# Attention output of a local-attention layer: value weights on two column halves, row sums taken elsewhere

### Which function is being tuned?

```python
qkv = shift_token(x) @ wqkv                    # q, k: l2 norm, scale, rotary
sim = einsum('bhwid,bhwjd->bhwij', bq, bk)     # 128 queries x 256 keys: own window and the one before
sim = where(mask, -big, sim)
attn = softmax(sim, axis=-1)
o = einsum('bhwij,bhwjd->bhwid', attn, bv)
x = x + o @ wo
h = layernorm(shift_token(x)) @ w1 + b1        # 256 -> 2 x 682
x = x + (a * gelu(g)) @ w2 + b2
```

### Which lines change?

The operands of the value product change places. The values (128 keys x 64) are the weights, and the turned probabilities move. For each window of keys, two neighbouring blocks of turned probabilities (256 columns) move at once. The two heads of a couple go to partitions 0 to 63 and 64 to 127 of the same bank, so the product comes out already turned, and the turning of the output is gone. The column of ones is gone: ScalarE's exponential writes the row sum as its accumulator output. GpSimd inverts the sums of a couple and spreads each over 64 columns, TensorE turns that tile (four blocks), ScalarE copies it, and VectorE scales the product with it. The split of the output goes couple by couple: ScalarE rounds, GpSimd subtracts. The steps at which the first sequence's wo product and normalization are placed move by up to one.

```diff
-        V = [R.sb(f"v{s}", [NT, LH, V1]) for s in two]
+        V = [R.sb(f"v{s}", [NT, LH, LD]) for s in two]
 # GpSimd
+def spread_inverses(j):
+    pool.wait_ge(*probs.at(t, 2 * j + 2))
+    nc.gpsimd.tensor_tensor(rden[j % COUPLE_BUFS][:], sums[j % COUPLE_BUFS][:], minus_one[:], ALU.pow)
+    hold(pool, K.pool_passed, *rd.now(t))
+    nc.gpsimd.tensor_copy(spread(j), rden[j % COUPLE_BUFS][:]... .broadcast_to([P, 2 * NT, LD]))
+def low_oT(j):
+    pool.wait_ge(*o_high.at(t, j + 1))
+    nc.gpsimd.tensor_tensor(OTL[s][:, k, :], OTF[s][:, k, :], plain(OT[s][:, k, :]), ALU.subtract)
 # VectorE
-                                nc.vector.tensor_tensor(OTL[s][:, k, :], ring.bank(name)[:], plain(OT[s][:, k, :]), ALU.subtract)
-                            if k >= VLAG:
-                                nc.vector.reciprocal(rden[u % RB][:], sums[:, :, LD])
-                                nc.vector.tensor_tensor(O[s][:, :, h * LD:(h + 1) * LD], sums[:, :, 0:LD], wide(rden...), ALU.mult)
+                            if k >= VLAG and k % 2:
+                                v.wait_ge(*ring.ready(t, ("o", j)))
+                                v.wait_ge(*ring.moved(t, ("r", j)))
+                                nc.vector.tensor_tensor(OTF[...], ring.bank(("o", j))[:], inverses(j), ALU.mult)
 # ScalarE
-                                    ins = nc.scalar.activation(x, x, ACT.Exp, bias=nmax[k % RB][:, w:w + 1], scale=-1.0)
+                                    ins = nc.scalar.activation(x, x, ACT.Exp, bias=nmax[k % RB][:, w:w + 1], scale=-1.0,
+                                                               accum_out=sums[k // 2 % COUPLE_BUFS][:, w, k % 2:k % 2 + 1])
+                            if VLAG <= k and k % 2 == 0:
+                                nc.scalar.activation(inverses((k - VLAG) // 2), ring.bank(name)[:], ACT.Copy)
+                            if k >= VLAG and k % 2:
+                                high_oT((k - VLAG) // 2)
 # TensorE
+                            if k >= VLAG and k % 2:
+                                for w in (0, 2, 1, 3):
+                                    n = 2 * P if w < NT - 1 else P
+                                    for u, part in zip(couple, (slice(0, LD), slice(LD, 2 * LD))):
+                                        mm = nc.tensor.matmul(bank[part, w * P:w * P + n], V[s][:, w, h, :],
+                                                              PT[u % TR][...][:, (2 * w + 1) * P:(2 * w + 1) * P + n],
+                                                              start=(w == 0), stop=(w == NT - 1))
-                                for w in range(NT):
-                                    for a in range(1 if w == 0 else 0, 2):
-                                        mm = nc.tensor.matmul(bank[:, w * V1:(w + 1) * V1], PT[u % TR][:, w, a, :], V[s][:, w - 1 + a, h, :], ...)
+                            if k >= VLAG and k % 2 == 0:
+                                pe.wait_ge(*rd_wide.at(t, j + 1))
+                                for w in range(NT):
+                                    mm = nc.tensor.transpose(bank[:, w * P:(w + 1) * P], inverses(j)[:, w * P:(w + 1) * P], K.ident[:])
-                            if k == OT_AT:
-                                turn_o(0)
-                        turn_o(1)
```

More of the change, by code:

```diff
@@ L1293, in layer_phase @@
     TURN_AT = {1: len(TILE_UNITS) - 2, 2: len(TILE_UNITS) - 1}
-    OT_AT, WO_AT, LATE_AT, NORM_AT, NT_AT = 12, 13, 15, 16, 18
+    WO_AT, LATE_AT, NORM_AT, NT_AT = 12, 14, 15, 17
     HIDDEN_PARTS = (0,), (1,), (2, 3), (4, 5)
-    U, V1 = len(HEAD_UNITS), LD + 1
+    U = len(HEAD_UNITS)
+    COUPLES, COUPLE_BUFS = U // 2, 4
     TLAG, PLAG, VLAG, RB, TR, TB = 2, 2, 4, 4, 3, 2
@@ L1320, in layer_phase @@
         SM, PT = ([R.sb(f"{n}{i}", [NT, 2, P]) for i in range(c)] for n, c in (("scores", RB), ("probsT", TR)))
-        nmax, rden = ([R.sb(f"{n}{i}", [NT]) for i in range(RB)] for n in ("nmax", "rden"))
+        nmax = [R.sb(f"nmax{i}", [NT]) for i in range(RB)]
+        sums, rden = ([R.sb(f"{n}{i}", [NT, 2]) for i in range(COUPLE_BUFS)] for n in ("sums", "rden"))
+        minus_one = R.sb("minus_one", [NT, 2])
         halves = [R.sb(f"halves{s}", [NT, 2, 6]) for s in two]
@@ L1333, in layer_phase @@
         QKR = [R.rounded(f"qkT{s}", [2 * PAIRS_H, S]) for s in two]
+        OTF = [x[:, 0:PAIRS_H, :] for x in QKT]
         OTL = [x[:, 0:PAIRS_H, :] for x in QKR]
+        inverses = lambda j: QKT[j // PAIRS_H][:, PAIRS_H + j % PAIRS_H, :]
+        spread = lambda j: QKT[j // PAIRS_H][:, PAIRS_H + j % PAIRS_H, :].rearrange("p (w d) -> p w d", d=LD)
         HH = [x[:, 0:MH, :] for x in QKR]
@@ L1356, in layer_phase @@
         groups = []
-        oT_groups = lambda s: [(("oT", s, k), "V") for k in range(PAIRS_H)]
         wo_groups = lambda s: [(("wo", s, g), "V") for g in range(NT // 2)]
@@ L1369, in layer_phase @@
                 groups += [(("qkT", TURN_AT[k], c), "S") for c in range(2)]
+            if k >= VLAG and k % 2:
+                groups += [(("o", (k - VLAG) // 2), "V")]
             if PLAG <= k < U + PLAG:
                 groups += [(("pT", k - PLAG, 0), "S"), (("pT", k - PLAG, 1), "V")]
-            if k >= VLAG:
-                groups += [(("o", k - VLAG), "V")]
-            if k == OT_AT:
-                groups += oT_groups(0)
+            if VLAG <= k < U + VLAG and k % 2 == 0:
+                groups += [(("r", (k - VLAG) // 2), "S")]
             if k == WO_AT:
@@ L1381, in layer_phase @@
                 groups += nT_groups(0)
-        groups += oT_groups(1)
         groups += hidden_groups(0, HIDDEN_PARTS[0]) + wo_groups(1)
@@ L1414, in layer_phase @@
         probs = Sig(R.sem("probs_ready"), U)
-        rd = Sig(R.sem("sums_inverted"), U)
+        rd = Sig(R.sem("sums_inverted"), COUPLES)
+        rd_wide = Sig(R.sem("inverses_spread"), COUPLES)
+        o_low = Sig(R.sem("oT_low"), COUPLES)
         stat = Sig(R.sem("stats_ready"), STREAMS * NT)
@@ L1471, in _ @@
                 for s in two:
-                    nc.gpsimd.memset(V[s][:, :, :, LD:V1], 1.0).then_inc(vones, 1)
                     nc.gpsimd.memset(plain(HT[s][:, 1, 0:1]), 0.0).then_inc(vones, 1)
                     nc.gpsimd.memset(plain(OB[s][:, 0:1]), 0.0).then_inc(vones, 1)
+                nc.gpsimd.memset(minus_one[:], -1.0).then_inc(consts, 1)
                 for x in (mask, shift, carry):
@@ L1518, in _, with add_b2, invert_deviation @@
                             nc.gpsimd.tensor_tensor(keys, keys, rn[i][:, LH:2 * LH].unsqueeze(2).broadcast_to([P, LH, LD]), ALU.mult).then_inc(*k_ready.up())
-                        for s in two:
+                        def spread_inverses(j):
+                            pool.wait_ge(*probs.at(t, 2 * j + 2))
+                            nc.gpsimd.tensor_tensor(rden[j % COUPLE_BUFS][:], sums[j % COUPLE_BUFS][:], minus_one[:], ALU.pow).then_inc(*rd.up())
+                            hold(pool, K.pool_passed, *rd.now(t))
+                            nc.gpsimd.tensor_copy(spread(j), rden[j % COUPLE_BUFS][:].rearrange("p w a -> p (w a)").unsqueeze(2).broadcast_to([P, 2 * NT, LD])).then_inc(*rd_wide.up())
+                        def low_oT(j):
+                            s, k = divmod(j, PAIRS_H)
+                            pool.wait_ge(*o_high.at(t, j + 1))
+                            nc.gpsimd.tensor_tensor(OTL[s][:, k, :], OTF[s][:, k, :], plain(OT[s][:, k, :]), ALU.subtract).then_inc(*o_low.up())
+                        def add_b2(s):
                             pool.wait_ge(*ring.moved(t, ("wo", s, NT // 2 - 1)))
                             nc.gpsimd.tensor_tensor(O[s][:, :, D:2 * D], Y[s][:], b2[:].unsqueeze(1).broadcast_to([P, NT, D]), ALU.add).then_inc(*yb2.up())
+                        def invert_deviation(s):
                             hold(pool, K.pool_passed, *stat.at(t, (s + 1) * NT))
@@ L1525, in _ @@
                             nc.gpsimd.tensor_tensor(rstd[s][:], vare[s][:], K.half[:, 0:NT], ALU.pow).then_inc(*rs.up())
-                        for x in (pstep, k_ready, roped, yb2, rs):
+                        spread_inverses(0)
+                        for j in range(1, COUPLES):
+                            spread_inverses(j)
+                            low_oT(j - 1)
+                            if j == WO_AT // 2 - 1:
+                                add_b2(0)
+                            if j == LATE_AT // 2 - 1:
+                                invert_deviation(0)
+                        low_oT(COUPLES - 1)
+                        add_b2(1)
+                        invert_deviation(1)
+                        for x in (pstep, k_ready, roped, yb2, rs, rd, rd_wide, o_low):
                             x.close()
@@ L1537, in low_hT @@
                             nc.vector.tensor_tensor(low, ring.bank(name)[:], plain(high), ALU.subtract).then_inc(*ring.out(name))
-                v.wait_ge(consts, 4)
+                v.wait_ge(consts, 5)
                 v.wait_ge(tgs, 1)
@@ L1595, in _ @@
```

(59 more changed lines are left out.)

### What did one profiled run look like?

How to read it: one execution, slowest core, us unless ns; L and a number is a source line. 1 busy time by engine, 2 the same in 40 slices (tenths; PEclk the granted TensorE clock), 3 DMA queues, 4 the chain that set the end, 5 groups by cost and what they waited for, 6 DMA issues and landing times.

```text
span 2280.1 us, 37691 instructions
## 1 busy us (share of the span) xinstructions
PE 1836.2 (81%) x11528; PEld 1556.5 (68%) x11528; DVE 1455.4 (64%) x4249; ACT 795.0 (35%) x1635; POOL 544.6 (24%) x481
## 2 busy tenths in 40 slices
PE   7678764116637579999999999987999999999998
PEld 6566554115425468878877877976887887787796
DVE  2368876774106687567658648648756765864864
ACT  2133211001201156246336326425634633633642
POOL 1023321302742270031123104106003112211410
PEclk8578875555878799999999999998999999999999
DMA  6264413102544420010010010030001001001001
GB/s 222 81 194 134 139 46 130 38 0 76 105 60 164 162 60 20 19 39 20 20 39 20 13 46 20 11 121 14 20 19 39 20 20 39 20 20 39 20 11 47
DMA packets 127211, 132.46 MB, mean 58 GB/s; under 512 B 33068, under 2 KB 117760, under 8 KB 125984
## 3 DMA queue, kind: packets, MB, share of 16 engines
q1 hardware_dynamic: 84768, 79.35, 11.5%
q10 hardware_dynamic: 36096, 42.08, 5.3%
q0 software_dynamic: 6144, 8.52, 2.3%
HBM read 82.51 MB, written 47.42 MB: 57 GB/s over the span
## 4 chain that ended last, share of the span: by engine, by line
PE 50%; DVE 8%; issue 4%; ACT 2%; POOL 1%; DVEq 0%; ACTq 0%; POOLq 0%
PE layer_bank L124 12%; PE layer_bank L125 10%; PE layer_bank L126 10%; PE layer_bank L1985 6%; PE layer_bank L1974 4%; PE layer_bank L1960 3%; PE layer_bank L1876 2%; PE layer_bank L1884 1%; ACT layer_scores L1803 1%; PE layer_bank L1902 1%; DVE layer_ss L1594 1%; DVE layer_scores L1562 1%; DVE layer_scores L1563 1%; DVE layer_o L1628 1%; DVE layer_along_t L1561 0%
## 5 line engine op out<-in xcount | busy, mean ns | idle before, releaser
L1513 POOL TENSOR_TENSOR layer_along_t<-layer_along_t,layer_scores 128x1024 f32<-128x1024 f32 x64 | 174.1, 2720 | 375.8 <-DVE layer_scores L1563 371.3
L1803 ACT ACTIVATE layer_scores<-layer_scores,layer_nmax 128x256 f32<-128x256 f32 (+1 forms) x512 | 208.7, 475 | 150.8 <-DVE layer_nmax L1653 150.8
L1985 PE MATMUL layer_bank<-layer_v,layer_probsT 128*128 128x65 f32 x1792 | 214.0, 272 | 0.7 <-ACT layer_probsT L1811 0.6
L1985 PEld LDWEIGHTS layer_bank<-layer_v,layer_probsT 128*128 128x128 f32 x1792 | 209.5, 192 | 1.9 <-ACT layer_probsT L1811 1.8
L124 PE MATMUL layer_bank<-layer_wqkv_high,layer_hT 128*128 128x512 f32 x384 | 159.1, 414 | 32.8 <-DVE layer_wqkv_low_r L1548 23.8
L1653 DVE CUSTOM_DVE_ANT_0 layer_scores<-layer_bank,layer_mask 128x256 f32<-128x256 f32 (+1 forms) x512 | 165.3, 387 | 18.0 <-PE layer_bank L1960 16.8
L1521 POOL TENSOR_TENSOR layer_o<-layer_y,layer_b 128x1024 f32<-128x1024 f32 x16 | 38.2, 2387 | 517.2 <-DVE layer_y L1608 517.2
L1832 ACT ACTIVATE layer_scores<-layer_bank,layer_b_g 128x512 f32<-128x512 f32 x96 | 66.0, 688 | 266.2 <-PE layer_bank L126 266.1
L126 PE MATMUL layer_bank<-layer_wqkv_high,layer_oT 128*128 128x512 f32 x384 | 154.2, 402 | 0.0
L125 PE MATMUL layer_bank<-layer_wqkv_low_r,layer_hT 128*128 128x512 f32 x384 | 154.0, 401 | 0.0
L124 PE MATMUL layer_bank<-layer_hT,layer_w_high 128*128 128x512 f32 (+1 forms) x384 | 153.0, 398 | 0.0
(11 more groups left out here) (301 smaller groups left out, 4410.2 us busy)
## 6 DMA issues: line engine op xcount, KB each, us to landing
layer_y<-y SPq DMA_DIRECT2D x18, 512.0 KB, 4.3
mlstm_m<-running_max SPq DMA_DIRECT2D x8, 1024.0 KB, 9.4
layer_along_t<-x SPq DMA_DIRECT2D x16, 512.0 KB, 4.4
y<-layer_o ACTq DMA_DIRECT2D x16, 512.0 KB, 3.7
out<-layer_along_t ACTq DMA_DIRECT2D x16, 512.0 KB, 5.5
expert_rows<-router_row ACTq DMA_DIRECT2D x8, 528.0 KB, 4.6
nrm_ctx<-ctx SPq DMA_DIRECT2D x8, 512.0 KB, 7.1
nrm_x<-x SPq DMA_DIRECT2D x8, 512.0 KB, 7.0
```

The lines of the kernel that those rows point to most:

```text
L1513: nc.gpsimd.tensor_tensor(T1[i][:], T1[i][:], T2[i], ALU.add).then_inc(*roped.up())
L1803: ins = nc.scalar.activation(x, x, ACT.Exp, bias=nmax[k % RB][:, w:w + 1], scale=-1.0)
L1985: mm = nc.tensor.matmul(bank[:, w * V1:(w + 1) * V1], PT[u % TR][:, w, a, :], V[s][:, w - 1 + a, h, :], start=(a == 0 or w == 0), stop=(a ...
```

### What were the times without the change?

| | |
|---|---|
| time, median of 3 | 2285.25 us (2281.09 to 2285.37) |
| profiled execution | 2281.82 us, span 2280.1 us |
| TensorE busy | 1836.2 us (81%) |
| VectorE busy | 1455.4 us (64%) |
| ScalarE busy | 795.0 us (35%) |
| GpSimd busy | 544.6 us (24%) |
| share of the last chain | TensorE 50%, VectorE 8%, ScalarE 2%, GpSimd 1% |
| value product, L1985, whole run | 1792 records, 214.0 us busy |
| turning the probabilities, L1974 | 896 records, 125.5 us busy |
| scores, L1960 | 1024 records, 121.6 us busy |

### Did it help?

The kernel needs nearly the same time, 0.4% more.

The changed kernel takes 2290.14 us (median of 20 runs, 2283.27 to 2301.15) against 2281.9 us before (20 runs): a ratio of 1.004, 95% interval 1.0027 to 1.0053. It is slower, by 0.4%. The profiled execution lies near the upper end, 2298.84 us with a span of 2297.1 us, so its trace shows a larger loss against the kernel before (spans 17.0 us apart) than the medians do (8.2 us). Over the 20 runs the mean granted clock goes from 0.879 in the short ones to 0.869 in the longest.

What follows compares the result with a forecast made beforehand. ScalarE was taken to bound the loop at 5.8 us a couple, 0.6 less than now: 5 us a turn, less 0.5 for waiting; 4.6 us x 8 turns is 37 us off, giving 2248 us, range 2215 to 2288.

Steps and rivals of the forecast that it cites:

- the two column halves work at once: Attention loop: the value product's column halves overlap as the scores' row halves do, taking 1.72 us; 1.5 us fall away.
- the couple: Attention loop: a couple takes 5.8 us, held by ScalarE, 0.6 less than now; TensorE's becomes about 5.4 us.
- The accumulator read: ScalarE in the attention loop: eight reads a couple, each priced at VectorE's 0.08 us.
- the end of the loop: End of each turn's attention loop: some 3 us of waiting stay.
- I take off 0.5 us a turn for both: End of loop: scaling and copies before the feed-forward, plus the first wo product's wait, cut the gain to 4.6 us a turn.
- the chain behind the last product: End of loop: a scaling and three ScalarE copies before the feed-forward products, about what the output's second turning took.
- the wait of the first wo product: Near the end of the loop: the first wo product waits for GpSimd's subtraction; no size of its own.
- the named risk: ScalarE in the loop: a read breaks the exponentials' overlap, costing 0.2 us; couple 6.8 us, near 2305 us; slower 0.18 overall.

### Why the forecast of a faster kernel was wrong

The forecast was 2248 us with a range of 2215 to 2288: 5 us a turn off the attention loop, less 0.5 us for waiting at its end. Measured were 2290.14 us, 0.4% slower than before.

**Main cause.** The gain of the shorter loop (6.8 us a turn) was given back by two new waits of TensorE at the end of each turn's attention loop, 3.6 us and 3.9 us, and by the lower clock that follows them. Most of both comes from the order of work on the other engines, not from the amount of it. With GpSimd computing the first sequence's inverse deviation ahead of, not behind, a couple's subtraction, the first wait fell to 1.7 us and the changed kernel took 2269.67 us; with the normalized rows rounded and split ahead of the last couple's scaling and rounding, the second wait fell to 0.9 us or less and it took 2253.41 us; with both, 2227.21 us, 0.9764 of the kernel before (0.9744 to 0.9785). The two orders alone turn 0.4% slower into 2.4% faster. No run took apart the 1.7 us that stay of the first wait; the order of the PSUM banks, by which TensorE has to wait for the normalization at all there, was not changed in any.

**Right: the two column halves work at once.** It was forecast that the value product of two heads would take what the scores take, 1.72 us. It took 1.67 us, where the two units took 3.2 us before; in the trace the first products of the two halves start 0.007 us apart. The Trainium skill, TensorEngine Tiling (Array Packing), section Theoretical Speedup, gives up to twice the speed where a dimension is at most 64; the trace agrees in that the halves run at once, with 2 x 896 columns in 1.67 us, as quick as the scores on two row halves. No run here has the same product without the halves, so the factor itself is not measured.

**Right in size, wrong in the engine: the couple.** Forecast were 5.8 us a couple, held by ScalarE, with TensorE at 5.4; measured 5.65 us, held by TensorE, with ScalarE just below it (11.00 of 11.30 us over two couples). Without the accumulator reads ScalarE fell to 9.63 us and two couples still took 11.29. So the time came out near in part by luck: TensorE took 0.25 us more than reckoned and ScalarE 0.3 us less. The accumulator read was taken at 0.08 us, after VectorE's, which was luck too: it is another engine's price, and it fits. ScalarE's busy time over two couples is 11.00 us with the reads and 9.63 us without, so 16 of them cost 1.37 us, 0.086 us each, though each one's own record is 195 ns long. From the first turned probabilities to the first wo product a turn went from 36.4 to 29.6 us, which includes the first turning of the output.

**Wrong: the end of the loop.** The step that failed is "I take off 0.5 us a turn for both", for the chain behind the last product and the wait of the first wo product. The wo product's wait was indeed small, 0.4 us. The chain behind the last product was named and sized at about 3 us, and it took 3.9 us; but it was set against the second turning of the output that falls away, as if work and waiting cost the same. They do not: the turning kept TensorE busy, the waiting is followed by 12 products in 5.3 instead of 2.9 us. And the first wait, 3.6 us, was not in the sum at all. To see it, two orders had to be read together: GpSimd's, in which the inverse deviation had slipped behind the subtraction of a couple's output, and that of the PSUM banks, in which the bank that the normalization empties is now next used by the turning of the last unit's probabilities. Behind this wait the turnings and the last product took 4.8 us (1660.76 to 1665.52, the end of the last product) instead of 3.1 us with the wait shortened (1645.10 to 1648.24 with GpSimd's order changed). Waits and lost clock in that turn of the trace: 3.6 + 3.9 + 1.6 + 2.4 = 11.5 us, against 1.1 + 0.3 us of waiting at the same place before; less the 1.7 us of the second turning (1660.67 to 1662.39 in the trace of before) that is a charge of 8.4 us, where the forecast had 0.5. The sum also left out a gain, which hides part of the miss: the first turning of the output, about 1.7 us a turn, fell away as well, and only the second had been set against the waiting. So with both orders changed the kernel could end below the forecast, at 2227.21 us, with 1.7 and 0.9 us of the waits still there.

**Wrong: the named risk.** A slower kernel was expected from ScalarE, by accumulator reads of 0.2 us. With the reads taken out the kernel took 2276.94 us, 13 us less, and both waits stood as they were (28.8 and 31.5 us in all). The reads cost something, part of it where a turn's loop starts (TensorE's waits for ScalarE's copies there were 2.1 us with them and 0.8 without), but not the gain.

**The clock.** The granted clock was 1.00 over two couples in the loop (2.4 GHz), and 0.66 and 0.50 in 5 us stretches behind the two waits, the second of which is the 1.2 GHz level. The Trainium skill, TensorE: Matmul & The Clock Gate, section What's actually happening, describes a gate that activity opens and idleness closes, with these two levels; the trace agrees, and with both waits shortened the stretches behind them ran at 1.00. The first wait was not followed by a fall each time: in seven of the eight turns of the profiled run the end of the loop took 20.4 or 20.5 us, in one 18.9 us, with the same wait of 3.6 us. That fits the spread of the runs, whose time rises from 2283 to 2301 us as their mean granted clock falls from 0.877 to 0.869.

### What carries over to other kernels?

When work moves to an idle engine, read that engine's program order at the seams of the loop as well as its load: GpSimd was busy 6.60 of 11.30 us, and still one small job queued behind another made 1.9 of the 3.6 us that TensorE waited there each turn. In a ring of banks in fixed order, count on to who takes each bank next after the change, above all a bank held over a long chain. A wait of the bounding engine costs more than its length if the clock falls behind it, so a wait may not be set against work of the same length.

### What did the hardware show that was not expected?

ScalarE's accumulator read has a record of 195 ns but costs the engine 0.086 us, because it overlaps the exponentials on both sides (16 reads, 11.00 against 9.63 us). GpSimd's power of 8 elements per partition took 1.64 us where 4 elements took 1.04 us, and its subtraction of 512 elements 1.09 us; spreading the eight results over 512 columns cost 0.62 us. A wait of TensorE of 1.7 us left the granted clock at 1.00 over the 5 us that followed, where waits of 3.6 and 3.9 us left 0.66 and 0.50; behind the 3.6 us the clock fell in seven of eight turns.

TensorE's groups last about 0.1 us longer next to a product on halves: four turned blocks take 0.53 us ahead of the value product (1424.83 to 1425.36) and 0.43 us ahead of the row shift (1648.55 to 1648.98), seven take 0.91 us between the value product and the scores (1427.03 to 1427.94), and took 0.77 us in the kernel before between two groups on the whole array (1418.40 to 1419.17). The new couple has more such neighbours than the old one, and this is the greater part of the 0.25 us by which TensorE's forecast of 5.4 us was short; that the change to halves is the cause was not tested.

```profile
1648.55 0.60 PE L2011 MATMUL layer_bank<-keep_ident,layer_qkT 128*128 128x128 f32 x4
...
1648.98 0.61 PE L1917 MATMUL layer_bank<-layer_y,layer_shift 128*128 128x128 f32 x4
```
